# Five staged weight chunks instead of four, eleven converted ones instead of twelve, and three buffers for token rows

## The chip, the cores and the metric

One Trainium2 chip, all 8 cores. Each core computes one of 8 sequences (2048 tokens of 1024 values) through the same layer with the same weights; nothing is exchanged between cores. The metric is the device time of one execution in microseconds, that of the slowest core. The engines of a core are named as in the profile: PE (TensorE matmul), PEld (its weight load), DVE (VectorE), ACT (ScalarE), POOL (GpSimd), SP (SyncE).

## What is computed

A layer norm, then attention and a mixture of experts side by side on its output, both added to the input:

```python
xn = _layernorm(x, axis=-1)
x = x + attention(xn, qkv_w, qkv_b, proj_w, proj_b) + experts(xn, gate_w, gate_b, w1, b1, w2, b2)
# attention: 16 heads of 64; scores = q k^T / 8, softmax, times v, projection by proj_w
# experts: 8 experts, each token goes to its top 2
gate_logits = x @ gate_w + gate_b
topk_vals, topk_idx = jax.lax.top_k(gate_logits, 2)
topk_w = jax.nn.softmax(topk_vals, axis=-1)
h = gelu(einsum('btd,edf->ebtf', x, w1) + b1)        # 1024 -> 4096 per expert
y = einsum('ebtf,efd->ebtd', h, w2) + b2              # 4096 -> 1024
output = einsum('ebtd,bte->btd', y, comb)             # comb: the two weights of each token
```

## The kernel before

It runs in four stages on each core: layer norm with the v product, attention (1024 steps of 128 keys by 512 queries for one head), the projection (16 tiles of 128 tokens), and the experts. Products are in bf16.

The experts' stage gathers the tokens of each expert into blocks of 128; with 8 experts and two per token that is at most 39 blocks (`NB`), in the order of the experts. The 4096 hidden values of an expert are cut into 16 chunks of 256 (`NCK`). A chunk's weights are a tile of 128 x 4096 bf16 (1.05 MB; as f32 in memory 2.1 MB): half of it the first product's, half the second's. For chunk c of block b TensorE makes the first product (L559, 16 matmuls), ScalarE the GELU (L674), and TensorE the second product (L573, 4 matmuls) two chunks later. So every block uses all 16 chunks, and when the expert changes, all 16 have to be loaded.

The chunks reach the on-chip memory in two ways.

- Chunks 0 to 3 (`NALT` = 4) are staged. GpSimd's DMA loads them as f32 and casts on the way into `wnext`, one block ahead, in two halves (`fetch_next`, L1132); VectorE copies `wnext` into `wck` (L1065), the tile that TensorE reads, as soon as the block before has used that chunk. The index list is built so that a load whose expert is the same as for the block before is out of bounds and moves nothing; the instruction and its semaphore are there all the same. The copies are made for every block.
- Chunks 4 to 15 come in six pairs (`NPAIR` = 6) straight into the place of the last block's pair, `wpair`, from a bf16 copy of the weights in memory (`fetch_pair`, L1137). That copy, `ws`, is made by this kernel: 24 DMAs from memory to memory (`convert`, L1086), 4 for each pair, cast f32 to bf16 while attention runs. They need no engine, but go through GpSimd's DMA queue, as do all the weight loads.

GpSimd issues these DMAs in an order written out by hand. During attention: the conversions, the experts' bias rows, and, from step 800, the four staged chunks of block 0 into `wck` (`fetch_first`, L1127). At the end of attention: the token rows of blocks 0 to 2 into `xl` (`load_block`, L1145), pairs 0 to 3 of block 0; after the projection pair 4, after its last stores pair 5, and then the staged chunks of block 1. Then for each block b, while block b-1 runs, at each of its 16 chunks (`done` = 1 to 16, counted by the semaphore `f2_mm`) one thing: the row load for b+2 at 1, halves of staged chunks for b+1 at 2, 3, 4, 5, 7, 9, 11, 13, pairs for b at 6, 8, 10, 12, 14, 16, and the addition of a finished block to the output (`add_block`, L1154) at 15.

TensorE transposes the rows of block b+1 after chunk 8 of block b (L536), and VectorE copies the result to `xT` (L1057). On VectorE's program that copy stands behind the four weight copies for block b+1.

The projection: SyncE loads the input rows of a tile into `xin` (L309, two buffers), TensorE makes the product (L522, with the experts' second bias in L527), VectorE adds the two into `x1o` (L1052), SyncE stores it (L312).

On-chip memory is laid out by hand: places are used again by later stages, so that a load of weights waits until the tensor that lay there is done with. `wpair` 2 and 3 lie where attention's v was, the `xl` rows where f32 weights were staged for casting, 180 KB into the arena.

## Time and profile before

| | us |
|---|---|
| median of 3 runs | 2368.21 (2368.1 to 2376.65) |
| the profiled execution | 2395.38 |
| its span, on the slowest core (core 0) | 2393.8 |
| spans of the cores | 2338.0 to 2393.8 |

| engine of core 0 | busy, us | share |
|---|---|---|
| PE | 2074.2 | 87% |
| ACT | 1136.8 | 47% |
| DVE | 1033.9 | 43% |
| POOL | 813.6 | 34% |

DMA moved 321.51 MB on core 0, 271.43 MB of it through GpSimd's queue. A busy share is an average over four stages; what a change of one stage is worth is read from that stage, from what its waits end on. "Clock" is the share of full speed that was granted to TensorE, whose two levels are 1.2 and 2.4 GHz. The DMA share is the mean busy share of the core's 16 DMA engines. A cast counts with the bytes that it writes.

### The profile page before, as it was taken

How to read it: one execution, taken by the hardware profiler on the slowest of the kernel's cores; microseconds unless marked ns; L12 is line 12 of the kernel's file. 1: busy time of each engine (PE TensorE's matmuls, PEld its weight loads, DVE VectorE, ACT ScalarE, POOL GpSimd, SP SyncE). 2: the span in 40 equal slices, each digit the busy share in tenths (PEclk: the TensorE clock that was granted, in tenths of full speed). 3: DMA queues.
4: the chain of work that ended last, by engine and by line, in shares of the span. 5: the costliest groups of instructions: out<-in, count | busy, mean ns of one | idle time of the engine just before them, and what ended most of it. 6: DMA issues, size and time to landing. Idle time of an engine off the chain costs nothing.

```text
span 2393.8 us, 55916 instructions; the slowest of 8 cores (2338.0 to 2393.8 us)
## 1 busy us (share of the span) xinstructions
PE 2074.2 (87%) x20227; PEld 1311.9 (55%) x20570; DVE 1033.9 (43%) x1147; ACT 1136.8 (47%) x2582; POOL 813.6 (34%) x715
## 2 busy tenths in 40 slices
PE   2778788888888889865899898998989999899997
PEld 1333344444444444431367676776767767676775
DVE  4248978887787888711222222222222222221220
ACT  4546678887888887740023233332323323233332
POOL 2030000001111000010156566565656656565651
PEclk9988799999999998877999999999999999999999
DMA  8899999999999999998748549176572848457211
GB/s 252 135 141 120 122 108 121 109 119 118 114 119 111 109 109 108 111 159 273 251 74 194 142 71 265 29 150 186 113 224 41 237 92 219 108 99 231 36 24 27
DMA packets 129028, 321.51 MB, mean 134 GB/s; under 512 B 67849, under 2 KB 68857, under 8 KB 122626
## 3 DMA queue, kind: packets, MB, share of 16 engines
q0 software_dynamic: 113856, 271.43, 68.4%
q1 hardware_dynamic: 14914, 46.50, 6.7%
q8 instruction: 179, 2.93, 0.5%
q14 instruction: 79, 0.65, 0.1%
HBM read 1063.98 MB, written 134.48 MB: 501 GB/s over the span
## 4 chain that ended last, share of the span: by engine, by line
PE 68%; DMA 14%; issue 8%; ACT 5%; DVE 3%; another core or an unknown queue 1%; SPq 1%; POOL 0%; ACTq 0%; POOLq 0%; DVEq 0%
PE pg L559 20%; PE pg L573 18%; PE pg L401 11%; DMA wpair<-ws,nidx 8%; PE pg L379 5%; PE pg L412 5%; PE pg L368 4%; DMA xin<-x 3%; ACT prob L650 2%; PE pg L333 2%; DMA xring<-x 2%; PE pg L522 1%; DMA wnext<-w,nidx 1%; DVE mqparts L974 1%
## 5 line engine op out<-in xcount | busy, mean ns | idle before, releaser
L674 ACT ACTIVATE hb<-pg,b1k 128x128 bf16<-128x128 f32 x1248 | 381.6, 364 | 814.2 <-PE pg L559 685.8
L974 DVE TENSOR_REDUCE mqparts<-pg 128x2 f32<-128x1024 f32 x512 | 616.0, 1222 | 149.5 <-PE pg L381 137.7
L650 ACT ACTIVATE prob<-pg 128x512 bf16<-128x512 f32 x1024 | 573.0, 595 | 184.4 <-PE pg L412 95.5
L559 PEld LDWEIGHTS pg<-xT,wpair 128*128 128x128 bf16 x7488 | 467.5, 99 | 164.9 <-issue 59.9
L559 PE MATMUL pg<-xT,wpair 128*128 128x128 bf16 x7488 | 508.5, 222 | 46.2 <-DMA wpair<-ws,nidx 40.5
L573 PE MATMUL pg<-wpair,hb 128*128 128x512 bf16 x1717 | 459.5, 385 | 13.5 <-issue 5.5
L401 PE MATMUL pg<-q,k 65*128 65x512 bf16 (+1 forms) x1001 | 395.3, 402 | 84.3 <-ACT prob L650 63.6
L1132 POOL DMA_INDIRECT wnext<-w,nidx x304 | 343.0, 1128 | 246.3 <-PE pg L573 178.1
L1137 POOL DMA_INDIRECT wpair<-ws,nidx x234 | 244.4, 1045 | 306.0 <-issue 176.8
L1070 DVE TENSOR_SCALAR yo<-pg,wslot 128x1024 f32<-128x1024 f32 x39 | 50.1, 1284 | 642.3 <-PE pg L573 600.6
L412 PEld LDWEIGHTS pg<-v_sb,prob 128*128 128x128 bf16 x4096 | 240.4, 101 | 130.1 <-issue 47.2
L412 PE MATMUL pg<-v_sb,prob 128*128 128x65 bf16 x4096 | 273.3, 199 | 8.9 <-issue 3.7
L1065 DVE COPY wck<-wnext 128x4096 bf16<-128x4096 bf16 x152 | 192.9, 1277 | 134.1 <-DMA wnext<-w,nidx 71.7
L573 PEld LDWEIGHTS pg<-wpair,hb 128*128 128x128 bf16 x1872 | 166.2, 99 | 120.9 <-issue 14.0
L379 PE MATMUL pg<-k,q 64*128 64x512 bf16 x512 | 206.6, 404 | 11.7 <-DVE mqparts L974 9.9
L381 PE MATMUL pg<-k,q 64*128 64x512 bf16 x512 | 207.2, 405 | 0.0
L401 PEld LDWEIGHTS pg<-q,k 128*128 128x128 bf16 (+1 forms) x1024 | 100.9, 99 | 188.2 <-issue 183.0
L1086 POOL DMA_DIRECT2D ws<-wp x24 | 17.9, 752 | 475.6 <-issue 417.7
L559 PEld LDWEIGHTS pg<-xT,wck 128*128 128x128 bf16 x2496 | 153.0, 98 | 42.4 <-issue 6.8
L559 PE MATMUL pg<-xT,wck 128*128 128x128 bf16 x2496 | 165.4, 220 | 5.8 <-DVE xT L1057 5.8
L368 PE MATMUL pg<-xnT,wqkbf 128*128 128x512 bf16 x420 | 152.2, 398 | 5.3 <-DVE q L992 2.0
L573 PE MATMUL pg<-wck,hb 128*128 128x512 bf16 x565 | 148.3, 380 | 5.4 <-issue 1.5
(146 smaller groups left out, 1130.2 us busy)
## 6 DMA issues: line engine op xcount, KB each, us to landing
ws<-wp POOLq DMA_DIRECT2D x24, 4096.0 KB, 242.6
xring<-x SPq DMA_DIRECT2D x16, 512.0 KB, 9.2
stg<-wqk SPq DMA_DIRECT2D x16, 512.0 KB, 15.8
xin<-x SPq DMA_DIRECT2D x16, 512.0 KB, 5.6
y<-x1o SPq DMA_DIRECT2D x16, 512.0 KB, 3.1
wnext<-w,nidx POOLq DMA_INDIRECT x304
stg<-wv SPq DMA_DIRECT2D x8, 512.0 KB, 10.0
xn<-xntok SPq DMA_DIRECT2D x16, 256.0 KB, 9.2
```

The costliest lines, as they stand in the source:

```text
L368: ins = e.matmul(bank, wqkbf[q % 2][:, dt * 256 + which * 128:dt * 256 + which * 128 + 128], xnT_r[:, dt, n4 * 512:(n4 + 1) * 512], start= ...
L379: e.matmul(half(n % 2, 1), q0[q % 3][0:64, qt * 128:(qt + 1) * 128], k0[q % 3][0:64, kn * 512:(kn + 1) * 512], start=True, stop=True)
L381: e.matmul(half(n % 2, 0), q1[q % 3][64:128, qt * 128:(qt + 1) * 128], k1[q % 3][64:128, kn * 512:(kn + 1) * 512], start=True, stop=True). ...
L401: e.matmul(half(2, u % 2), kk[q % 3][0:rows, kt * 128:(kt + 1) * 128], qq[q % 3][0:rows, qc * QC:(qc + 1) * QC], start=True, stop=True).th ...
L412: ins = e.matmul(half(3, 0)[:, qt * 65:qt * 65 + 65], prob[u % NPR][:, qt * 128:(qt + 1) * 128], v_sb[:, vo:vo + 65], start=(kt == 0 and q ...
L559: ins = e.matmul(f1[s % NF1][:, f * BT:(f + 1) * BT], chunk(b, c)[:, f * 1024 + dt * 128:f * 1024 + (dt + 1) * 128], xT[b % 2][:, dt * 128 ...
L573: ins = e.matmul(half(2 + b % 2, hh), hb[(s - LAG) % NHB][:, f * BT:(f + 1) * BT], chunk(b, c)[:, w2 + hh * 512:w2 + hh * 512 + 512], star ...
L650: e.activation(prob[u % NPR][:, :], half(2, u % 2), AF.Exp, bias=0.0, scale=1.0 / 8.0).then_inc(sm["exp"])
L674: e.activation(hb[s % NHB][:, f * BT:(f + 1) * BT], f1[s % NF1][:, f * BT:(f + 1) * BT], AF.Gelu, bias=b1k[:, 2 * s + f:2 * s + f + 1], sc ...
L974: e.reduce_max(parts[:, :, qt, kn], pg[n % 2][:, :].rearrange("p (h c) -> p h c", h=2), AX.X).then_inc(sm["red"])
L1132: e.indirect_dma_start(wnext[c][:, k * 2048:(k + 1) * 2048], None, d_we[c][k], bass.IndirectOffsetOnAxis(ap=nidx2[:, b:b + 1], axis=0), bo ...
L1137: e.indirect_dma_start(wpair[p][:, :], None, d_ws[p], bass.IndirectOffsetOnAxis(ap=nidx[:, b:b + 1], axis=0), bounds_check=last, oob_is_er ...
```

## The change

Chunk 4 becomes a staged one (`NALT` = 5, `wnext[4]` and `wck[4]`). Chunks 5 to 14 are five pairs, and chunk 15 is loaded alone into `wlast`, from a bf16 copy `wsl` of its own (2 conversions). There are 22 conversions where there were 24. The row buffers `xl` become three, at another place, where attention's output lay before it was transposed; so the first row loads now wait for the last transposes (`at_tr`). On VectorE the rows of block 1 are copied before the weight copies for block 1.

```diff
-NALT = 4
-NPAIR = (NCK - NALT) // 2
+NALT = 5
+NPAIR = 5
...
-    wnext = [at(f"wnext{c}", [128, 4096], BF16, (140 + 8 * c) * K) for c in range(NALT)]
-    wpair = [at(f"wpair{i}", [128, 8192], BF16, (113, 81, 32, 48, 65, 97)[i] * K) for i in range(NPAIR)]
+    wnext = [at(f"wnext{c}", [128, 4096], BF16, (140, 148, 156, 164, 180)[c] * K) for c in range(NALT)]
+    wlast = at("wlast", [128, 4096], BF16, 40 * K)
+    wpair = [at(f"wpair{i}", [128, 8192], BF16, (113, 81, 48, 65, 97)[i] * K) for i in range(NPAIR)]
...
-    xl = [at(f"xl{i}", [128, 1024], BF16, 180 * K + i * 2 * K) for i in range(4)]
+    xl = [at(f"xl{i}", [128, 1024], BF16, 133 * K + i * 2 * K) for i in range(3)]
...
         spread_block(0)
+        spread_block(1)
         for b in range(NB):
             if b + 1 < NB:
                 for c in range(NALT):
                     e.wait_ge(s_wnext[c], 32 * (b + 1))
                     e.wait_ge(sm["f2_mm"], NCK * b + c + 1)
                     e.tensor_copy(wck[c][:, :], wnext[c][:, :]).then_inc(sm["cp"])
-                spread_block(b + 1)
+                if b >= 1:
+                    spread_block(b + 1)
...
-        for i in range(NCV0, 4 * NPAIR):
+        for i in range(NCV0, 4 * NPAIR + 2):
             convert(i)
...
         e.wait_ge(sm["qk_mm"], 64)
-        for c in range(NALT):
+        for c in range(4):
             e.wait_ge(sm["exp"], 800 + 16 * c)
             fetch_first(c)
         e.wait_ge(sm["dump"], 16 * 6)
         e.wait_ge(sm["cast"], N_END)
-        for b in range(3):
-            load_block(b)
         e.wait_ge(sm["s2_mm"], NU)
         e.wait_ge(sm["av_mm"], NU)
-        for p in range(NPAIR - 2):
+        fetch_first(4)
+        for p in range(3):
             e.wait_ge(s_cv[p], 64)
             fetch_pair(0, p)
+            if p == 0:
+                e.wait_ge(sm["at_tr"], 16)
+                for b in range(3):
+                    load_block(b)
+        e.wait_ge(s_cv[NPAIR], 32)
+        fetch_last(0)
         e.wait_ge(sm["pj_mm"], NT)
...
-        nexts = {2: (0, 0), 3: (0, 1), 4: (1, 0), 5: (1, 1), 7: (2, 0), 9: (2, 1), 11: (3, 0), 13: (3, 1)}
+        nexts = {2: (0, 0), 3: (0, 1), 4: (1, 0), 5: (1, 1), 6: (2, 0), 8: (2, 1), 10: (3, 0), 12: (3, 1),
+                 14: (4, 0), 15: (4, 1)}
+        pairs = {7: 0, 9: 1, 11: 2, 13: 3}
...
+                if done in pairs:
+                    fetch_pair(b, pairs[done])
+                if done == 15:
+                    fetch_pair(b, 4)
+                if done == 16:
+                    fetch_last(b)
                     if b >= 2:
                         add_block(b - 2)
```

What this moves on three queues, word for word from the order of the built programs (line numbers of each file). First GpSimd at the end of attention, from the last staged chunk of block 0 to the last pair of block 0, before:

```order
L1127 DMA wck3_119<-w2_3,nidx 128x2048
L1145 DMA xl0_130<-xn,tid 128x1024
L1145 DMA xl1_131<-xn,tid 128x1024
L1145 DMA xl2_132<-xn,tid 128x1024
L1137 DMA wpair0_124<-ws0,nidx 128x8192
L1137 DMA wpair1_125<-ws1,nidx 128x8192
L1137 DMA wpair2_126<-ws2,nidx 128x8192
L1137 DMA wpair3_127<-ws3,nidx 128x8192
L1137 DMA wpair4_128<-ws4,nidx 128x8192
L1137 DMA wpair5_129<-ws5,nidx 128x8192
```

And now:

```order
L1138 DMA wck3_119<-w2_3,nidx 128x2048
L1138 DMA wck4_120<-w1_4,nidx 128x2048
L1138 DMA wck4_120<-w2_4,nidx 128x2048
L1148 DMA wpair0_127<-ws0,nidx 128x8192
L1161 DMA xl0_132<-xn,tid 128x1024
L1161 DMA xl1_133<-xn,tid 128x1024
L1161 DMA xl2_134<-xn,tid 128x1024
L1148 DMA wpair1_128<-ws1,nidx 128x8192
L1148 DMA wpair2_129<-ws2,nidx 128x8192
L1154 DMA wlast_126<-wsl,nidx 128x4096
L1148 DMA wpair3_130<-ws3,nidx 128x8192
L1148 DMA wpair4_131<-ws4,nidx 128x8192
```

The row loads went behind the first pair, the fifth staged chunk came in ahead of it, and ahead of the projection's end (which the last two pairs wait for) there are three pairs and the last chunk where there were four pairs.

Second, GpSimd within a block of the experts' stage, from the last chunks of the block before the one that is running (the pairs of a block and the add) to the first pair of the next, before:

```order
L1132 DMA wnext3_123<-w2_3,nidx2 128x2048
L1137 DMA wpair4_128<-ws4,nidx 128x8192
L1154 DMA y<-yo0_142,tid 2176x1024
L1137 DMA wpair5_129<-ws5,nidx 128x8192
L1145 DMA xl1_131<-xn,tid 128x1024
L1132 DMA wnext0_120<-w1_0,nidx2 128x2048
L1132 DMA wnext0_120<-w2_0,nidx2 128x2048
L1132 DMA wnext1_121<-w1_1,nidx2 128x2048
L1132 DMA wnext1_121<-w2_1,nidx2 128x2048
L1137 DMA wpair0_124<-ws0,nidx 128x8192
```

And now:

```order
L1143 DMA wnext4_125<-w2_4,nidx2 128x2048
L1148 DMA wpair4_131<-ws4,nidx 128x8192
L1154 DMA wlast_126<-wsl,nidx 128x4096
L1170 DMA y<-yo0_143,tid 2176x1024
L1161 DMA xl2_134<-xn,tid 128x1024
L1143 DMA wnext0_121<-w1_0,nidx2 128x2048
L1143 DMA wnext0_121<-w2_0,nidx2 128x2048
L1143 DMA wnext1_122<-w1_1,nidx2 128x2048
L1143 DMA wnext1_122<-w2_1,nidx2 128x2048
L1143 DMA wnext2_123<-w1_2,nidx2 128x2048
L1148 DMA wpair0_127<-ws0,nidx 128x8192
```

One more staged half stands ahead of the first pair, and the add went behind the last weights. A whole block has 18 of these instructions where it had 16.

Third, VectorE at the start of the experts' stage (`xT0` and `xT1`: rows of blocks 0 and 1; the copies into `wck` are those for block 1; `yo0`: block 0's result), before:

```order
L1057 COPY xT0_144<-pg1 128x1024
L1065 COPY wck0_116<-wnext0_120 128x4096
L1065 COPY wck1_117<-wnext1_121 128x4096
L1065 COPY wck2_118<-wnext2_122 128x4096
L1065 COPY wck3_119<-wnext3_123 128x4096
L1057 COPY xT1_145<-pg1 128x1024
L1070 TENSOR_SCALAR yo0_142<-pg2,wslot 128x1024
```

And now:

```order
L1062 COPY xT0_145<-pg1 128x1024
L1062 COPY xT1_146<-pg1 128x1024
L1071 COPY wck0_116<-wnext0_121 128x4096
L1071 COPY wck1_117<-wnext1_122 128x4096
L1071 COPY wck2_118<-wnext2_123 128x4096
L1071 COPY wck3_119<-wnext3_124 128x4096
L1071 COPY wck4_120<-wnext4_125 128x4096
L1077 TENSOR_SCALAR yo0_143<-pg2,wslot 128x1024
```

Block 1's rows moved ahead of the copies; in later blocks the rows still stand behind them, and there are five.

## Rows read from the trace of the kernel before

**Rows 1.** Span and mean granted TensorE clock, two cores.
```profile
core 0: 2393.8 us, clock 0.948
core 1: 2384.6 us, clock 0.958
```

**Rows 2.** Timeline of GpSimd, core 0: start us, length us, what, [idle before].
```profile
418.97 2.97 POOL L1086 DMA_DIRECT2D ws<-wp  x4 [159.96 <-issue]
```

**Rows 3.** Stretches of core 0; the last three columns are clock, DMA share, GB/s.
```profile
400.00:500.00 100.00, 87.48 (x815) 46.76 (x829) 80.33 (x89) 82.35 (x146) 2.97 (x4) 1.00 1.00 116
...
1000.00:1050.00 50.00, 40.67 (x365) 24.66 (x368) 13.40 (x23) 40.66 (x70) 2.61 (x3) 0.83 1.01 136
1052.00:1090.00 38.00, 19.71 (x78) 7.13 (x80) 6.57 (x8) 1.02 (x1) 4.99 (x4) 0.78 1.03 195
1090.00:1130.00 40.00, 16.84 (x53) 5.53 (x54) 3.67 (x3) 0.00 (x0) 0.00 (x0) 0.70 0.95 315
...
1196.00:1220.00 24.00, 21.46 (x208) 14.90 (x210) 3.68 (x3) 7.38 (x24) 7.41 (x8) 0.86 1.02 167
```

**Rows 4.** Timeline of TensorE, core 0, at the end of attention.
```profile
1050.76 0.54 PE L412 MATMUL pg<-v_sb,prob 128*128 128x65 bf16 x12
```

**Rows 5.** Timeline of VectorE, core 0, in the projection.
```profile
1076.74 1.23 DVE L1052 TENSOR_TENSOR x1o<-pg,xin 128x1024 f32<-128x1024 f32 x1 [20.13 <-DMA xin<-x]
...
1101.45 1.23 DVE L1052 TENSOR_TENSOR x1o<-pg,xin 128x1024 f32<-128x1024 f32 x1 [18.92 <-DMA xin<-x]
...
1143.03 1.23 DVE L1052 TENSOR_TENSOR x1o<-pg,xin 128x1024 f32<-128x1024 f32 x1 [4.65 <-PE pg L527]
...
1177.43 1.23 DVE L1052 TENSOR_TENSOR x1o<-pg,xin 128x1024 f32<-128x1024 f32 x1 [3.08 <-PE pg L527]
```

**Rows 6.** The projection's sums on core 5: durations in ns, first and last start.
```profile
L1052 DVE TENSOR_TENSOR x1o<-pg,xin x16: 1223/1224/1225, 1051.9 to 1173.6; 128x1024 f32<-128x1024 f32 x16
```

**Rows 7.** Timeline of TensorE, core 0, at the first and last expert change.
```profile
1333.87 1.05 PE L559 MATMUL pg<-xT,wpair 128*128 128x128 bf16 x16 [0.63 <-DMA wpair<-ws,nidx]
...
1335.62 1.06 PE L559 MATMUL pg<-xT,wpair 128*128 128x128 bf16 x16
...
1343.33 1.86 PE L559 MATMUL pg<-xT,wpair 128*128 128x128 bf16 x16 [5.79 <-DMA wpair<-ws,nidx]
...
1346.70 1.91 PE L559 MATMUL pg<-xT,wpair 128*128 128x128 bf16 x16
...
1349.71 0.50 PE L559 MATMUL pg<-xT,wck 128*128 128x128 bf16 x6
...
2201.99 1.32 PE L559 MATMUL pg<-xT,wpair 128*128 128x128 bf16 x16 [3.85 <-DMA wpair<-ws,nidx]
```

**Rows 8.** Waits on core 0 after 1050 us: total us, times, longest.
```profile
PE pg L559 <- DMA wpair<-ws,nidx: 40.5, 13, 5.9
```

**Rows 9.** The same wait on core 1.
```profile
PE pg L559 <- DMA wpair<-ws,nidx: 19.7, 8, 4.2
```

**Rows 10.** A stretch of core 0 behind the first change, as rows 3.
```profile
1345.00:1350.00 5.00, 4.78 (x31) 3.09 (x31) 0.00 (x0) 1.32 (x4) 0.98 (x1) 0.57 0.03 2
```

**Rows 11.** Timeline of TensorE, core 0: block 1's first chunk.
```profile
1223.25 1.87 PE L559 MATMUL pg<-xT,wck 128*128 128x128 bf16 x16 [4.72 <-DVE xT L1057]
```

**Rows 12.** Timeline of GpSimd, core 0, around the first change.
```profile
1298.17 0.99 POOL L1137 DMA_INDIRECT wpair<-ws,nidx  x1 [0.30 <-issue]
...
1319.42 2.42 POOL L1145 DMA_INDIRECT xl<-xn,tid  x1 [0.31 <-issue]
```

**Rows 13.** Stretches of core 0 ahead of the first change, as rows 3.
```profile
1292.00:1294.00 2.00, 2.00 (x24) 1.38 (x22) 1.47 (x2) 0.62 (x2) 1.70 (x2) 1.00 0.59 162
1294.00:1296.00 2.00, 1.95 (x22) 1.38 (x21) 0.41 (x1) 0.62 (x2) 1.70 (x2) 1.00 0.08 7
```

**Rows 14.** Two blocks without loads, core 0: PE, PEld, DVE, ACT, POOL busy, then as rows 3.
```profile
1548.06:1576.12 28.06, 27.67 (x321) 20.72 (x326) 6.88 (x6) 9.60 (x32) 17.07 (x16) 1.00 0.27 44
...
1380.06:1408.12 28.06, 27.28 (x313) 20.09 (x317) 6.92 (x6) 8.74 (x28) 19.48 (x16) 1.00 0.21 30
```

**Rows 15.** Timeline of VectorE, core 0, around the first change.
```profile
1318.73 1.40 DVE L1065 COPY wck<-wnext 128x4096 bf16<-128x4096 bf16 x1 [0.53 <-PE pg L573]
```

49 lines of the change are left out of this document (29 added, 20 removed).

## The prediction

> **What bounds the kernel now.** I read the cores first, then DMA and TensorE by stretches, then who waits for whom, then single instructions at the places that wait. Core 0 is the slowest, core 1 is 9.2 us behind it [rows 1]. Two things hold TensorE up, and both are weights on their way.
>
> The first is the projection. GpSimd's DMA queue carries the 24 conversions of expert weights. GpSimd fills it and then stands until places are free: it waited 160 us for four places until 419 us [rows 2], some 40 us for each. A conversion writes 1024x2048 bf16, 4.19 MB; at 116 GB/s [rows 3] that is 36 us. All that is issued later stands behind them: first the staged chunks of block 0, then four pairs (8.4 MB). Attention's last product on core 0 stands at 1050.76 us [rows 4], and the DMA engines stay full to 1130 us (shares 1.01, 1.03 and 0.95) [rows 3]. The projection needs an x row tile per step, and in that crowd a tile comes late: the first, third and eighth sums of VectorE start at 1076.74, 1101.45 and 1143.03 us, and then they run on at 4.3 us each to the sixteenth at 1177.43 [rows 5]. Sixteen at that pace are 69 us; they took 127 from attention's end. Core 5's first sum is 25 us earlier than core 0's, and its last is at 1173.6 [rows 5, 6]: the DMA backlog, not attention, sets when this stage ends.
>
> The second is each change of expert, seven on core 0. The twelve pair-loaded chunks start when the old pairs come free and do not arrive in time: TensorE waits 0.63 us and then 5.79 us at the last two pairs [rows 7], 40.5 us in 13 waits over the run on core 0 [rows 8] and 19.7 us in 8 waits on core 1 [rows 9]. After such a wait the granted clock is down, 0.57 over five us [rows 10], so mostly at 1.2 and not at 2.4 GHz: two chunks take 1343.33 to 1349.71, 6.4 us, where the slot before was 1.75 [rows 7]. That is another 2.9 us.
>
> **The change part by part.** *Two conversions fewer.* They take 2 x 36 to 2 x 40 us from the queue, take 76. On core 0 the last conversion ends near 1056 us: of the bytes moved from 1052 to 1130 us (38 x 195 and 40 x 315, 20.0 MB) the pairs, the token rows, the four staged chunks, and the x tiles and y stores account for all but some 0.7 MB, which is 6 us of converting. It will end near 980, and the four staged chunks, 4.2 MB at the 167 GB/s of the later staged loads [rows 3], land by 1006. The queue is then empty until attention ends. What comes after is the fifth staged chunk (1.05 MB at 167, 6 us), three pairs, the last chunk and three row tiles: 8.1 MB. Pairs and row tiles now take 1090 to 1130 for 9.2 MB beside the x tiles, 230 GB/s; so 8.1 MB take 35 us, and the burst runs from 1054 to 1095. The first two sums stay where they are, since they meet the same crowd; the third comes at about 1096, and thirteen more at 4.3 us end at 1152. **Minus 25 us.** Bounds: 12, if the burst is served like 1052 to 1090 (195 GB/s with everything in it); 40, if it hardly disturbs the x tiles, as on a core whose attention ends earlier and whose burst ends earlier with it. The fifth chunk's two loads and the row tiles moved behind the first pair cost three or five issues of 1 to 1.3 us, all long before block 0 begins; the new wait for the last transposes ahead of the row tiles has only two pairs and the last chunk queued behind it, and is met when attention's last transposes are, 2 us after its last product. The new wait for the last chunk's conversions, with the later pairs behind it, is long met, as they end near 980.
>
> *Block 1.* TensorE waits 4.72 us for block 1's rows [rows 11], since their copy stands behind four weight copies, and these behind their loads. With the rows first, chunk 0 runs after the first weight copy, but a fifth chunk, 6.3 us of load, has to come, and chunk 4 is wanted only 7 us after chunk 0. The stall moves from the rows to the weights. GpSimd's staged loads for block 2 wait for the weight copies, as before, and block 1's pairs queue behind them, as before. **0 us**, between 4 gained and 5 lost.
>
> *Changes of expert.* Pair loads shrink from 12 to 11 MB. The twelve take from the end of the issue at 1299.2 [rows 12] to 1343.1, 3.65 us per MB: minus 3.6. The first pair is now issued after the seventh chunk instead of the sixth, plus 1.75, and GpSimd comes to it late: from the 15th chunk on it has a staged load, a pair, the last chunk, the y add, a row load and five staged loads; at 0.99 + 0.30 us each, 1.9 for the add, 2.4 for the row load and some 1.5 for the stretching below, that is 15.9 us against 8 slots of 1.75, 14.0. It was 0.7 late before, so plus 1.2. The last chunk is wanted one slot later, minus 1.75. Together minus 2.4; with no lag minus 3.6, with a lag of three us more none. I take 2.2 a change. All seven stalls are longer (the shortest is 3.85 [rows 7]), so seven changes give **minus 15 us** on core 0. What is left sits ahead of chunk 13 rather than at the end. Half of the seven clock falls may go with it, **minus 9** (0 to 18). On core 1, in proportion to 19.7 of 40.5, minus 7 and minus 4.
>
> *A fifth staged chunk per change* costs 6.3 us of DMA in the block before. The four staged chunks now drain at about 1293.3 (share 0.59, then 0.08 [rows 13]), five us before the first pair's issue at 1298.17 [rows 12] and eight before where that will be; the fifth just fits. Each us over comes off the gain, seven times.
>
> *One more copy and two more issues per block.* VectorE works 7 of 28 us [rows 14]; the copy is hidden there. The y add goes behind the last chunk, one slot later: VectorE needs its buffer a block after that. Of three row buffers the one to be loaded was transposed half a block before, so that wait costs nothing. It costs GpSimd time: the row load beside a copy took 2.42 us, that copy starts at 1318.73 [rows 12, 15], where an issue alone takes 0.99. So one issue per block is stretched by up to 1.4 us, which is in the lag above. The Trainium skill, "SBUF — State Buffer", section "SBUF: two separate sides", says why this would be: while VectorE copies through two ports, GpSimd cannot write the descriptors of its DMAs. By that rule the fifth copy takes up to 7 x 1.3 = 9 us back, which would make the sum 2332; the rows agree in kind.
>
> **The sum.** Core 0: 2393.8 - 25 - 15 - 9 = 2345. Core 1: 2384.6 - 25 - 11 = 2349, so it becomes the slowest. The profiled execution, 2395.4, falls by 45 to about 2350; it lay 27 us above the median of the runs shown, and the work removed is the same there, so 2368.2 - 45 gives **2323 us**.
>
> **Rivals.** *Projection alone* (A): the fifth chunk's load and GpSimd's lag eat the gain at the changes. For it: only eight us of room for 6.3 us of load, with eight cores reading at once. Then 25 us go, 2343. *All of it* (B): the runs shown are ruled by a core that gains 40 at the projection and loses its clock falls too; 40 + 15 + 18 = 73, 2295. For it: core 5's last sum. *The change does not shorten the backlog* (C): if the conversions had ended well before attention, the crowd would be pairs alone and the burst 12 MB against 9. Against it: the DMA engines show no pause between 1000 and 1130 us [rows 3]. Then only some 8 us at the changes are left, 2360. *GpSimd becomes the bound* (D, slower): a block without loads has 16 issues, 19.48 us busy [rows 14] and 16 gaps of 0.30, 24.3 of 28.06 us. Eighteen make 26.9 and, with a fifth stretched issue, 28.3. TensorE needs each pair's semaphore even where nothing is loaded, so past 28.06 every us costs 38 blocks one. From 28.7 on it eats the projection's 25; at 29.7 a block it costs 62 - 25, 2405. Against it: the other block shows 17.07 us busy, which makes 25.9, and the lag is caught up between chunks 7 and 13, where one issue stands per slot.
>
> **Chances.** Forecast 0.60, A 0.16, B 0.11, C 0.06, D 0.07. The range, 2286 to 2350, takes in A and the forecast with all but the worst of its bounds, and B with 9 us below it, for cores whose attention ends still earlier. A measurement of this kernel tells 0.5%, 12 us, from no change: faster than 2356 holds the forecast, A and B, 0.87; C is the same, 0.06; D slower, 0.07.
>
> **What would show it.** Right: 22 conversions; a DMA share well under 1 somewhere between 1000 and 1050 us; the third sum within 45 us of attention's end and the sixteenth near 1150 on core 0; waits on pairs and on the last chunk near 25 us in all on core 0; a first wait at chunk 13. Wrong: a DMA share of 1 up to 1130; a wait of TensorE for the fifth staged chunk in later blocks; GpSimd with no idle time in blocks without loads; the stall at a change no shorter than 5.8 us on average.

## The result: slower, though the gains that were forecast are there

| | before | after |
|---|---|---|
| median of the runs of the set, us | 2372.43 (2368.1 to 2385.71) | 2417.61 (2408.23 to 2466.66) |
| profiled execution, us (longest core's span) | 2395.4 (2393.8) | 2421.99 (2420.3) |
| ratio of the runs, 95% interval | 1 | 1.0168 (1.0102 to 1.0233) |

The changed kernel is 1.7% slower; 2323 us was forecast. In some executions one die runs at a lower granted clock, or the time is over 1.5% above the kernel's shortest; ratios leave these out, and where a profiled execution was such a one (b_fours, a_m8, a_mruns and ctl_after below) only its stalls are used. The cores of the kernel after, as for before in [rows 1], two of each die:

```profile
core 0: 2401.3 us, clock 0.960
core 1: 2420.3 us, clock 0.966
...
core 4: 2266.3 us, clock 0.972
core 5: 2275.0 us, clock 0.974
...
die 0 (median of its cores): 2397.1 us, clock 0.967
die 1 (median of its cores): 2284.5 us, clock 0.973
```

The two dies have parted. Cores 4 to 7 stood at 2338.0, 2371.2, 2388.2 and 2378.5 us before and end at 2266.3, 2275.0, 2294.0 and 2304.3: 72 to 96 us sooner. Cores 0 to 3 gained nothing in sum. The granted clock is much the same on both dies and is not what parts them.

**The projection** gained what was forecast, and more. Stretches of core 0, columns as in [rows 3], whose first three they answer:

```profile
1000.00:1050.00 50.00, 33.43 (x285) 19.29 (x283) 7.92 (x14) 27.06 (x45) 9.93 (x9) 0.77 0.36 92
1052.00:1090.00 38.00, 26.61 (x100) 9.28 (x99) 7.35 (x6) 0.00 (x0) 0.00 (x0) 0.82 0.90 312
1090.00:1130.00 40.00, 40.00 (x169) 14.80 (x169) 11.02 (x9) 0.00 (x0) 0.00 (x0) 1.00 0.70 241
```

The DMA share from 1000 to 1050 us is 0.36 where it was 1.01: the backlog is gone before attention ends. Attention's last product, and the first, third and sixteenth sums of VectorE, which answer to [rows 4] and [rows 5]:

```profile
1033.36 0.55 PE L417 MATMUL pg<-v_sb,prob 128*128 128x65 bf16 x12
```
```profile
1054.16 1.23 DVE L1057 TENSOR_TENSOR x1o<-pg,xin 128x1024 f32<-128x1024 f32 x1 [14.94 <-DMA xin<-x]
...
1075.44 1.23 DVE L1057 TENSOR_TENSOR x1o<-pg,xin 128x1024 f32<-128x1024 f32 x1 [15.61 <-DMA xin<-x]
...
1131.53 1.22 DVE L1057 TENSOR_TENSOR x1o<-pg,xin 128x1024 f32<-128x1024 f32 x1 [3.08 <-PE pg L532]
```

The last sum comes 45.9 us earlier on core 0 (1177.43 to 1131.53), 17.4 of which attention itself had gained by its end. On the eight cores it comes 42 to 63 us earlier. From the fourth sum on they run at 4.3 us or a little less, as forecast.

**The experts' stage** holds the loss. What TensorE waited for from 1050 us on (us in total, times, longest), first core 1, then core 4; they answer to [rows 8] and [rows 9]:

```profile
PE pg L564 <- issue: 82.6, 121, 3.1
PE pg L578 <- issue: 24.6, 43, 1.3
...
PE pg L564 <- DMA wpair<-ws,nidx: 0.4, 1, 0.4
```
```profile
PE pg L564 <- DVE wck L1071: 9.1, 3, 4.1
...
PE pg L564 <- DMA wpair<-ws,nidx: 1.0, 2, 0.8
PE pg L578 <- issue: 0.2, 1, 0.2
```

The waits on pairs are nearly gone on both (19.7 us before on core 1). In their place core 1 has 107 us of "issue": TensorE stands still, and nothing that the profile shows is what it waits for. Cores 0 to 3 have 78.6, 107.2, 69.2 and 83.0 us of it, cores 4 to 7 0.2 at most. Before, it was 12.4, 23.5, 5.5 and 15.1 us on cores 0 to 3, again from 1050 us on, and none on core 4. The rows were there to be read in the trace of before, and the prediction did not use them; here is core 1 of the kernel before, from 1240 to 2390 us:

```profile
PE pg L559 <- issue: 11.1, 19, 1.1
PE pg L573 <- issue: 6.1, 11, 1.0
```

Where does it stand still? Core 1 of the kernel after, TensorE and then GpSimd (start, length, what, idle before it):

```profile
1512.69 1.12 PE L564 MATMUL pg<-xT,wck 128*128 128x128 bf16 x16
1513.65 1.03 PE L578 MATMUL pg<-wck,hb 128*128 128x512 bf16 x4
1515.07 0.33 PE L564 MATMUL pg<-xT,wck 128*128 128x128 bf16 x3 [0.40 <-issue]
1516.54 0.89 PE L564 MATMUL pg<-xT,wck 128*128 128x128 bf16 x13 [1.14 <-issue]
```
```profile
1509.25 0.98 POOL L1143 DMA_INDIRECT wnext<-w,nidx  x1 [1.67 <-PE pg L578]
1510.50 0.99 POOL L1143 DMA_INDIRECT wnext<-w,nidx  x1 [0.27 <-issue]
1511.76 0.99 POOL L1148 DMA_INDIRECT wpair<-ws,nidx  x1 [0.27 <-issue]
1513.03 0.99 POOL L1154 DMA_INDIRECT wlast<-wsl,nidx  x1 [0.27 <-issue]
1514.28 1.61 POOL L1170 DMA_INDIRECT y<-yo,tid  x1 [0.27 <-issue]
```

The stall of 1.14 us lies between the third and the fourth of sixteen products of one group, which have no wait between them, and it comes behind five indirect DMAs that GpSimd started 1.26 us apart. This pair of rows gave the theory that the experiments test. To see whether it holds throughout, I took each whole us of the stage on a core, counted the indirect DMAs that GpSimd had started in the 6 us before it, and summed the stalls over 0.1 us by the count at their start (from 1240 to 2380 us). What stands here is stall per us of time spent at that count:

```
kernel, cores            2 or fewer   3       4       5
after, 0 to 3            0.000        0.007   0.117   0.320
after, 4 to 7            0.000        0.000   0.000   0.000
```

On cores 0 to 3 it is nothing at two, a tenth of the time at four, a third at five. Cores 4 to 7 spent 2257 us at four and 372 at five without one stall.

### The profile page after: what moved, and what is told of

Read it like the earlier page. It is cut to its first block, busy times and chain, and to the rows that moved or that the text cites. A ratio compares the mean times of both kernels' runs of the same rounds, so it can differ in the third digit from the quotient of the medians.

```text
span 2420.3 us, 56564 instructions; the slowest of 8 cores (2266.3 to 2420.3 us)
## 1 busy us (share of the span) xinstructions
PE 2113.9 (87%) x20570; PEld 1309.3 (54%) x20570; DVE 1072.4 (44%) x1185; ACT 1126.3 (47%) x2582; POOL 899.1 (37%) x791
## 4 chain that ended last, share of the span: by engine, by line
PE 79%; issue 9%; ACT 4%; DMA 4%; DVE 3%; SPq 0%; another core or an unknown queue 0%; DVEq 0%; ACTq 0%; POOLq 0%; POOL 0%
PE pg L564 24%; PE pg L578 23%; PE pg L406 11%; PE pg L384 5%; PE pg L417 5%; PE pg L373 5%; PE pg L527 2%; ACT prob L655 2%; PE pg L338 2%; DMA xring<-x 2%; DVE mqparts L979 1%; DMA wpair<-ws,nidx 1%; DMA xin<-x 1%; PE pg L541 1%; ACT q L624 1%
## 5 line engine op out<-in xcount | busy, mean ns | idle before, releaser
L1143 POOL DMA_INDIRECT wnext<-w,nidx x380 | 425.2, 1119 | 249.5 <-PE pg L578 143.1
L564 PEld LDWEIGHTS pg<-xT,wpair 128*128 128x128 bf16 x6240 | 389.1, 99 | 136.5 <-issue 47.2
L564 PE MATMUL pg<-xT,wpair 128*128 128x128 bf16 x6240 | 429.3, 221 | 32.3 <-issue 31.3
L406 PE MATMUL pg<-q,k 128*128 128x512 bf16 (+1 forms) x1024 | 393.5, 391 | 50.8 <-ACT prob L655 39.0
L578 PE MATMUL pg<-wpair,hb 128*128 128x512 bf16 x1560 | 406.9, 381 | 16.1 <-issue 15.5
L1071 DVE COPY wck<-wnext 128x4096 bf16<-128x4096 bf16 x190 | 231.1, 1245 | 201.2 <-PE pg L578 80.9
L1148 POOL DMA_INDIRECT wpair<-ws,nidx x195 | 195.9, 1004 | 230.0 <-PE pg L578 96.3
L564 PE MATMUL pg<-xT,wck 128*128 128x128 bf16 x3120 | 224.2, 222 | 52.7 <-issue 51.3
L564 PEld LDWEIGHTS pg<-xT,wck 128*128 128x128 bf16 x3120 | 197.3, 99 | 108.2 <-issue 64.0
L578 PE MATMUL pg<-wck,hb 128*128 128x512 bf16 x780 | 210.9, 393 | 8.0 <-issue 6.6
## 6 DMA issues: line engine op xcount, KB each, us to landing
stg<-wqk SPq DMA_DIRECT2D x16, 512.0 KB, 17.4
```

The lines of the kernel that those rows point to most:

```text
L406: e.matmul(half(2, u % 2), kk[q % 3][0:rows, kt * 128:(kt + 1) * 128], qq[q % 3][0:rows, qc * QC:(qc + 1) * QC], start=True, stop=True).th ...
L564: ins = e.matmul(f1[s % NF1][:, f * BT:(f + 1) * BT], chunk(b, c)[:, f * 1024 + dt * 128:f * 1024 + (dt + 1) * 128], xT[b % 2][:, dt * 128 ...
L578: ins = e.matmul(half(2 + b % 2, hh), hb[(s - LAG) % NHB][:, f * BT:(f + 1) * BT], chunk(b, c)[:, w2 + hh * 512:w2 + hh * 512 + 512], star ...
L1071: e.tensor_copy(wck[c][:, :], wnext[c][:, :]).then_inc(sm["cp"])
L1143: e.indirect_dma_start(wnext[c][:, k * 2048:(k + 1) * 2048], None, d_we[c][k], bass.IndirectOffsetOnAxis(ap=nidx2[:, b:b + 1], axis=0), bo ...
```

## The experiments

The theory: GpSimd's indirect loads, started close together, hold TensorE up on the cores of one die. The rivals: the new DRAM tensors or the fifth VectorE copy; a slower supply on this die that weight waits had hidden before; and, once the first runs were in, several answers to what it is about an issue. All kernels ran on five more chips.

All runs in one table; stall is the "issue" idle of TensorE from 1200 us on in us a core, in the one execution of each that was profiled; "shortest" is the shortest of its executions, and ratios, where there are any, are to the kernel before on the same chip.

| chip | run | issues a block | stall, the die that stalls | other die, most | shortest, us | ratio (95%) |
|---|---|---|---|---|---|---|
| I | a_merged | 13 | 0.8, 0.2, 0, 0.9 | 0.2 | 2305.8 | 0.9635 (0.9585 to 0.9686) |
| I | b_extra | 18 | 42, 66, 46, 82 | 0.9 | 2450.7 | 1.0293 (1.0229 to 1.0357) |
| I | b_fours | 16 | 98, 121, 32, 48 | 1.5 | 2444.0 | |
| I | b_copy | 16 | 42, 56, 2, 22 | 0.7 | 2393.9 | 1.0064 (0.9979 to 1.0148) |
| II | b_merged | 12 | 1, 3, 1, 0 | 0.9 | 2369.5 | |
| II | a_merged_2 | 13 | 3, 8, 10, 14 | 0.7 | 2305.0 | 0.9647 (0.9606 to 0.9689) |
| II | a_m128 | 18 | 49, 73, 66, 86 | 0.2 | 2397.3 | 1.0107 (1.0038 to 1.0177) |
| II | a_m8 | 18 | 57, 79, 132, 145 | 0.2 | 2409.7 | |
| III | a_mruns | 13 | 13, 37, 18, 49 | 0 | 2366.4 | 0.9968 (0.9909 to 1.0027) |
| III | a_even | 18 | 43, 62, 45, 64 | 40 | 2391.1 | 1.0106 (0.9989 to 1.0223) |
| III | a_mset | 13 | 9, 21, 1, 0 | 0.2 | 2302.9 | 0.9752 (0.9597 to 0.9907) |
| III | ctl_before | 16 | 27, 40, 2, 5 | 0.4 | 2367.7 | 1.0005 (0.9921 to 1.0088) |
| IV | ctl_after | 18 | 63, 86, 54, 70 | 0 | 2395.9 | |
| IV | a_mspaced | 13 | 1, 1, 3, 0 | 0.2 | 2309.5 | 0.9711 (0.964 to 0.9783) |
| IV | a_mwaits | 13 | 1, 3, 2, 3 | 1.1 | 2304.7 | 0.9707 (0.9656 to 0.9757) |
| IV | a_msync | 13 | 0, 0, 34, 41 | 0 | 2322.5 | |
| V | a_waits | 18 | 66, 77, 66, 75 | 16 | 2422.6 | |
| V | a_msync3 | 13 | 3, 3, 1, 2 | 8 | 2323.0 | 0.9799 (0.976 to 0.9838) |

The die that stalls is cores 4 to 7 on chips I, II and IV and cores 0 to 3 on III and V, and on the chip of the first traces.

**Fewer issues.** Each staged chunk comes by one load instead of two halves, the same bytes:

```diff
-        def fetch_next(b, c, k):
-            e.indirect_dma_start(wnext[c][:, k * 2048:(k + 1) * 2048], None, d_we[c][k],
+        def fetch_next(b, c):
+            e.indirect_dma_start(wnext[c][:, :], None, d_we[c],
...
-        nexts = {2: (0, 0), 3: (0, 1), 4: (1, 0), 5: (1, 1), 6: (2, 0), 8: (2, 1), 10: (3, 0), 12: (3, 1),
-                 14: (4, 0), 15: (4, 1)}
+        nexts = {2: 0, 4: 1, 6: 2, 10: 3, 14: 4}
```

> The changed kernel with each staged chunk loaded by one issue instead of two halves: 13 issues a block on GpSimd instead of 18, the same bytes. Theory 1 (TensorE's instruction supply on cores 0 to 3 starves where GpSimd starts indirect loads close together; in the changed kernel no stall where 2 issues or fewer started in the last 6 us, 0.10 to 0.15 us of stall per us where 4 did): 13 issues in 28 us are one in 2.2 us, so the idle time put down to issue in the experts' stage falls from 65 to 106 us on cores 0 to 3 to under 10 us, their blocks come down to 28.5 to 29 us as on cores 4 to 7, and the time to 2290 to 2330 us. Rival 2 (the new tensors in DRAM, or the fifth VectorE copy): both are still there, so 2400 to 2425 us. Rival 3 (the weight waits hid a supply that is slower on these cores in any case): 2390 to 2425 us.

It came as theory 1 had it. Waits of TensorE on core 7 of a_merged, the slowest core:

```profile
PE pg L564 <- DMA wpair<-ws,nidx: 23.0, 16, 3.2
PE pg L564 <- issue: 0.9, 2, 0.4
```

And 60 us of core 4, a core of the die that stalls on this chip (columns as in [rows 14], with us first):

```profile
1500.00:1560.00 60.00, 60.00 (x695) 44.30 (x694) 17.65 (x15) 20.66 (x66) 35.11 (x28) 1.00 0.89 187
```

TensorE is busy for all of it with 28 GpSimd issues in it; core 1 of the changed kernel was busy for 54.80 of the same 60 us. The tensors and the copy are still there, so they are not the cause, and the weight waits are as short as in the changed kernel, so they hid nothing. **This version is faster than both kernels**, by 3.65% against before.

**Two issues added to the kernel before**, and nothing else of the change:

```diff
+                if done in (14, 15) and b + 1 < NB:
+                    fetch_spare(b + 1, done - 14)
```

> The kernel before with two more indirect loads a block (into spare room, never read, with the index of the staged loads, so nearly all of them skipped), at the places of the changed kernel's fifth chunk (done 14 and 15); tensors, copies, conversions unchanged. Theory 1: 18 issues a block with four in a row at done 14 to 16, so instruction stalls of TensorE on cores 0 to 3 rise from 6 to 17 us to 30 to 60 us and the time by 20 to 45 us, to 2390 to 2415; cores 4 to 7 show none. Rival 2 and rival 3: within 8 us of before, stalls as before.

Waits of TensorE on core 7 and, behind it, core 0 of b_extra:

```profile
PE pg L561 <- issue: 60.7, 115, 1.2
PE pg L575 <- issue: 21.4, 32, 1.1
```
```profile
PE pg L561 <- DMA wpair<-ws,nidx: 47.4, 14, 6.1
...
PE pg L575 <- issue: 0.9, 4, 0.2
```

The stalls are made by two loads that bring hardly a byte, and the time rises by 2.9%, more than the 20 to 45 us expected. They fall on this chip on cores 4 to 7, where the changed kernel's first trace had none. The changed kernel itself has them on cores 4 to 7 of chip IV (ctl_after): the die goes with the chip, not with the kernel.

**The kernel before, its issues held back to fours:**

```diff
-                e.wait_ge(sm["f2_mm"], NCK * (b - 1) + done)
+                if done % 4 == 1 or done == 2:
+                    e.wait_ge(sm["f2_mm"], NCK * (b - 1) + (done + 3) // 4 * 4)
```

> The kernel before with its 16 issues a block held back and sent in fours (at done 4, 8, 12 and 16), none added. Theory 1 in the form that closeness counts: runs of four at 1.26 us, so 40 us of instruction stall or more on cores 0 to 3 (before: 6 to 17), 2395 to 2440 us; cores 4 to 7 show none, and at the changes of expert up to 5 us more wait for pairs on all cores. Theory 1 in the form that only the number counts: stalls as before, at most the 5 us at each of seven changes. Rival 2 and rival 3: the same as that.

Stalls of 98 and 121 us on cores 4 and 5, about twice those of b_copy on the same chip, though this execution took 2507 us and the shortest 2444.0, so the size is not safe. The cores of the other die have waits on pairs of 50 to 60 us where b_copy has 27 to 32, so 3 to 4 us more at each of seven changes, within the 5 expected.

**A fifth copy and three unused tensors in the kernel before:**

```diff
+    d_un = [nc.dram_tensor(f"un{i}", [E * 128, 4096], F32, kind="ExternalInput").ap() for i in range(2)]
+    d_unb = nc.dram_tensor("unb", [E * 128, 4096], BF16).ap()
...
+                e.wait_ge(sm["cp"], NALT * (b + 1))
+                e.tensor_copy(spare[:, :], wck[NALT - 1][:, 0:3584]).then_inc(sm["spare"])
```

> The kernel before with a fifth VectorE copy a block (128x3584, into spare room, never read) and three unused tensors in DRAM of the sizes of the new ones; issues unchanged. Theory 1: stalls as before (6 to 17 us on cores 0 to 3), time within 8 us of before. Rival 2: the stalls of the changed kernel on cores 0 to 3, 65 us or more, and 2410 to 2440 us. Rival 3: as before.

The time is as before (0.6%, the interval holds 1), so rival 2 cannot carry the loss. But two cores had 42 and 56 us of stall, over what theory 1 and rival 3 said and under rival 2; ctl_before below shows that the unchanged kernel has up to 40 us on some chips.

**The kernel before, merged in the same way**, beside the merged changed kernel on one chip; the edit is that of a_merged with `nexts = {2: 0, 4: 1, 7: 2, 11: 3}`.

> The kernel before with each of its four staged chunks loaded by one issue instead of two halves: 12 issues a block instead of 16, nothing else of the change. Theory 1: instruction stalls on all cores under 5 us; the waits on pairs at the changes of expert and the late end of the projection stay, so about 2345 to 2365 us, and what stands between this run and the changed kernel merged in the same way (2309) is what the change itself is worth without its stalls, 35 to 55 us. A rival (the merge shortens the loads themselves and would help the kernel before as much): within 10 us of the changed kernel merged.

> The changed kernel with merged staged loads once more, beside the three others of this set on the same chip: 2300 to 2320 us, instruction stalls under 5 us on every core, whichever die of this chip is the one that stalls.

b_merged has hardly any stall (2.8 us at most), and it keeps the rest: core 0 waits on pairs for 32.2 us, and its last sum comes at 1167.2 us. Shortest against shortest the change is worth 2369.5 - 2305.0 = 64.5 us here, more than the 35 to 55 expected. The merge alone does nothing for the kernel before (shortest 2364.9 on this chip). The gain needs both. The stalls of a_merged_2 reached 14 us on one core, where under 5 were expected.

**What about an issue is it?** Five more loads a block behind the staged ones of the merged kernel, of 128 rows, then of 8:

```diff
+        def fetch_spare(b, c):
...
+            e.indirect_dma_start(spare[c][:, :], None, d_b1r,
+                                 bass.IndirectOffsetOnAxis(ap=nidx2[0:8, b:b + 1], axis=0),
...
+        spares = {3: 0, 5: 1, 8: 2, 12: 3, 15: 4}
```

> The changed kernel merged (13 issues a block), with five more indirect loads a block right behind the staged ones, of 128 rows each into spare room that nobody reads, with the index of the staged loads, so skipped in most blocks (128 bytes a row where not): 18 issues a block again, without the bytes of the second halves. Theory 1: the stalls of the changed kernel come back on one die, 50 us or more on its cores, 2380 to 2440 us. A rival (it is the bytes of the separate halves or their places, not the issues): 2300 to 2320 us.

> As the run before, but the five more loads have 8 rows each instead of 128: 18 issues a block, with 13 x 128 + 40 rows instead of 18 x 128. If the number of issues starves TensorE, the stalls are as with 128 rows (50 us or more, 2380 to 2440 us); if it is the rows (a skipped row still leaves a packet of its own), they are as in the merged kernel, under 5 us, and 2300 to 2325 us.

Core 5 in both, first with 128 rows, then with 8:

```profile
PE pg L566 <- issue: 56.8, 98, 1.5
PE pg L580 <- issue: 16.5, 37, 0.9
```
```profile
PE pg L566 <- issue: 59.2, 111, 1.3
PE pg L580 <- issue: 19.6, 37, 1.1
```

The rows that a load lists make no difference: 73 and 79 us. The remark in what I expected, that a skipped row still leaves a packet of its own, does not hold: on core 5 both runs have 5920 packets more in GpSimd's queue than a_merged_2 (100848 against 94928), 32 for each of 185 loads, whether it lists 128 rows or 8. So the bytes that a load moves are not the cause; its start, with the 32 packets that come with it, is. (Cores 6 and 7 of a_m8, 132 and 145 us, had the lowest clocks, 0.960 and 0.954, and are left aside.)

**Closeness or number?** First 13 issues in runs, then 18 spread over the block:

```diff
+                hold = 6 if done <= 6 else 11 if done <= 11 else 16
-                e.wait_ge(sm["f2_mm"], NCK * (b - 1) + done)
+                e.wait_ge(sm["f2_mm"], NCK * (b - 1) + hold)
```
```diff
+        plan = ((2, "x"), (4, (0, 0)), (6, (0, 1)), (7, (1, 0)), (9, (1, 1)), (11, (2, 0)), (13, (2, 1)),
+                (14, 0), (16, (3, 0)), (18, 1), (20, (3, 1)), (22, 2), (23, (4, 0)), (25, (4, 1)),
+                (27, 3), (29, "y"), (30, 4), (32, "w"))
...
+                done = NCK * (b - 1) + half_step // 2
+                if half_step % 2:
+                    e.wait_ge(sm["f1_mm"], done + LAG + 1)
```

> The changed kernel merged, its 13 issues a block held back and sent in runs of four, four and five (at done 6, 11 and 16), none added. If issues starve TensorE only where they follow each other closely (each 1.26 us behind the last; stall per us in the trace of the changed kernel 0.10 to 0.15 where 4 started in the last 6 us, 0.3 to 0.5 where 5 did): about 0.85 us a block from the fours and 0.4 from the five, 25 to 60 us of stall on the cores of the die that stalls, and 2330 to 2370 us. If the number in a block decides: stalls under 12 us as merged, and only later loads, 2305 to 2330 us.

> The changed kernel with its 18 issues a block, but spread evenly over the block (one every 0.9 or 1.75 us, by waits on the first and the second products in turn), so that no more than two stand close. If closeness alone decides: stalls on the die that stalls fall from 60 to 105 us to under 25 us, 2310 to 2350 us. If the number in a block decides (18 in 28 us are 3.9 in every 6 us): 50 us or more of stall, 2380 to 2430 us.

Core 3 of a_mruns, with only 13 issues, and core 1 of a_even:

```profile
PE pg L564 <- issue: 44.3, 78, 1.4
PE pg L564 <- DMA wpair<-ws,nidx: 30.1, 17, 4.3
PE pg L578 <- issue: 4.5, 11, 0.6
```
```profile
PE pg L564 <- issue: 40.8, 72, 1.8
PE pg L578 <- issue: 20.2, 37, 1.1
```

Runs bring stalls back with 13 issues, so the number alone does not decide. The other half of the question stays open, since a_even did not get its spread. Its places stand 0.9 or 1.75 us apart and an issue takes 1.26 us with its gap, so issues still came one straight behind the other. GpSimd on core 1 of a_even:

```profile
1540.51 0.99 POOL L1143 DMA_INDIRECT wnext<-w,nidx  x1 [0.27 <-issue]
1541.77 0.99 POOL L1143 DMA_INDIRECT wnext<-w,nidx  x1 [0.27 <-PE pg L564]
1543.03 0.99 POOL L1143 DMA_INDIRECT wnext<-w,nidx  x1 [0.27 <-issue]
1544.29 0.99 POOL L1143 DMA_INDIRECT wnext<-w,nidx  x1 [0.27 <-issue]
1545.54 1.00 POOL L1148 DMA_INDIRECT wpair<-ws,nidx  x1 [0.27 <-issue]
```

The same count as above, on the die that stalls of each run, and for the kernel before on the chip of the first traces:

```
kernel, cores            3       4       5
before, 0 to 3           0.003   0.020
ctl_after, 4 to 7        0.008   0.117   0.293
a_m128, 4 to 7           0.008   0.114   0.351
a_m8, 4 and 5            0.005   0.122   0.289
b_extra, 4 to 7          0.005   0.104   0.124
a_mruns, 0 to 3          0.008   0.135
a_even, 0 to 3           0.002   0.095   0.195
a_waits, 0 to 3          0.009   0.142   0.306
ctl_before, 0 and 1      0.022   0.061
b_copy, 4 and 5          0.036   0.088
b_fours, 4 and 5         0.053   0.282   0.184
```

Seven of these runs agree within 0.095 to 0.142 at four issues. But the count does not explain the two kernels that this document compares. On cores 0 to 3 of one chip the kernel before spent 29% of the stage at four or five (1337 of 4560 us) and the changed kernel 41% (1886), yet the one lost 0.020 us per us at four and the other 0.117. What parts them is how many issues follow each other without a pause. Take an issue as part of a run when it starts less than 1.5 us behind the one before. The first column is the number of issues a core that were fourth or later in a run, the others are stall per us while the last issue, at most 2.5 us old, was third, fourth, or fifth and later (1240 to 2260 us):

```
kernel, cores          issues    3       4       5 and later
before, 0 to 3           10      0.015   0.190
after, 0 to 3            80      0.014   0.153   0.524
ctl_after, 4 to 7        78      0.025   0.158   0.481
a_m128, 4 to 7           85      0.016   0.136   0.477
a_m8, 4 and 5            90      0.018   0.156   0.467
b_extra, 4 to 7          67      0.008   0.149   0.378
a_mruns, 0 to 3          61      0.005   0.151
a_even, 0 to 3           83      0.012   0.143   0.412
a_waits, 0 to 3          57      0.017   0.411   0.417
b_fours, 4 and 5         77      0.085   0.427
ctl_before, 0 and 1      11      0.074   0.425
b_copy, 4 and 5           8      0.126   0.421
a_merged, 4 to 7          1      0.000
a_mspaced, 4 to 7         0
```

This holds the kernel before and the changed one together: where a run gets to its fourth issue both lose much the same (the kernel before over 95 us in all), and the changed kernel has eight times as many such issues. The merged kernel has one a core. It is not the whole: ctl_before and b_copy have most of their stall in shorter runs, and the two cores of a_msync below have 38 us of it with one such issue each. Whether 18 issues with a real pause after every third would stall, no run shows.

**Other work on GpSimd** at the same five places, three memsets each:

```diff
+                if done in spares and b + 1 < NB:
+                    for _ in range(3):
+                        fill(spare[:, :], 0.0)
```

> The changed kernel merged (13 issues a block), with three memsets of 128x256 on GpSimd at each of the five places where the runs with five more loads had an issue (into spare room). If the start of an indirect load is what starves TensorE: no stalls over those of the merged kernel (under 25 us on any core), 2300 to 2330 us. If any further work or any more instructions on GpSimd do it: 40 us or more on one die, 2360 to 2440 us.

21 us at most, as the first of the two had it: a busy GpSimd is not enough. Whether the 9 and 21 us on two cores come from the memsets or from this chip's merged kernel, which was not run there, is open.

**The two kernels, unchanged:**

> The kernel before, unchanged, for its trace on the chip of this set. By theory 1 its 16 issues a block leave some stall on one die, less than with 18: 5 to 60 us on the four cores of one die (the kernel before took 2365 to 2530 us on the last two chips, more than its stalls of 6 to 17 us in the first trace would give), and none on the other die. A rival (stalls only with the change): none on either die.

> The changed kernel, unchanged, on the chip of this set, beside its merged forms: 2405 to 2450 us, 50 to 130 us of instruction stall on the cores of one die, so 90 to 130 us more than the merged form with spaced issues.

The kernel before stalls 2 to 40 us on one die, as expected; it loses to its own issues on some chips, too. The changed kernel had 54 to 86 us; its shortest run, 2395.9 us where 2405 or more was expected, is 86 to 91 us behind a_mspaced and a_mwaits on the same chip.

**13 issues, evenly spaced**, in the manner of a_even:

```diff
+        plan = ((2, "x"), (4, "n0"), (7, "n1"), (10, "n2"), (12, "y"), (15, 0), (17, "n3"), (20, 1), (22, 2),
+                (25, "n4"), (27, 3), (30, 4), (32, "w"))
```

> The changed kernel merged, its 13 issues a block spaced evenly (one every 1.75 or 2.6 us, by waits on the first and second products in turn), so that at most 3 start in any 6 us. In the traces so far the stall per us is 0.00 to 0.03 where 3 started in the last 6 us and 0.05 to 0.28 where 4 did, on every kernel. Theory 1: stalls under 8 us on every core (merged: up to 14 us), 2295 to 2315 us. If closeness below four does not matter: as merged, 2305 to 2325 us.

No stall above 3.2 us. The time is no better than a_merged's: pairs are issued later, and cores wait for them 11 to 30 us.

**Is it TensorE's instructions that run short?** Eight fulfilled waits more a step, in the merged and then in the changed kernel:

```diff
+                for _ in range(4):
+                    e.wait_ge(sm["pj_ev"], NT)
                 for f in range(2):
                     for dt in range(ND):
...
+                for _ in range(4):
+                    e.wait_ge(sm["pj_ev"], NT)
                 for f in range(2):
                     w2 = 2048 + f * 1024
```

> The changed kernel merged, with eight more waits a step on TensorE, all long fulfilled: 831 instructions a block instead of 703, the products and GpSimd's 13 issues unchanged. If what starves is the supply of TensorE's instructions (GpSimd's issues slow the supply, TensorE's appetite is the other side), 18% more appetite brings stalls back on one die at 13 issues: 40 us or more on its cores above those of the other die, 2350 to 2420 us. If the stall lies elsewhere (in the reading of operands, in what a product waits for), the added waits cost the same on both dies, and the difference between the dies stays under 20 us.

> The changed kernel (18 issues a block, staged halves separate) with eight more waits a step on TensorE, all long fulfilled: 831 instructions a block instead of 703. The merged kernel bore them without stalls; here supply is short already. If TensorE lacks instructions by their number, the stalls of the changed kernel on the die that stalls (54 to 105 us a core) rise to 120 us or more, 2470 us or more. If what is held up does not go by the number of instructions: 50 to 110 us as without them, 2390 to 2440 us.

Core 1 of a_waits:

```profile
PE pg L566 <- issue: 58.9, 104, 1.3
PE pg L582 <- issue: 17.9, 40, 1.2
```

18% more instructions change nothing, with 13 issues (at most 3.1 us) or with 18 (66 to 77 us). That TensorE lacks instructions by their number, which is how I had first put it, falls.

**Transfers started by SyncE**, five a block of 8 rows, then fifteen:

```diff
+        for b in range(1, NB - 1):
+            for c in range(NALT):
+                e.wait_ge(sm["f2_mm"], NCK * (b - 1) + (3, 5, 8, 12, 15)[c])
...
+                e.dma_start(spare[c][:, :], d_b1r[0:8, :]).then_inc(s_spare[c], 16)
```

> The changed kernel merged, with five more transfers a block of 8 rows of 128 bytes, issued by SyncE instead of GpSimd, at the places where the runs with five more loads had theirs: 18 transfers a block, 13 of them from GpSimd. If it is GpSimd's way of issuing that starves TensorE: as merged, stalls under 25 us, 2300 to 2330 us. If any transfer started does it: stalls of 50 us or more on one die, 2380 to 2440 us.

> The changed kernel merged (13 issues a block on GpSimd), with 15 small transfers a block from SyncE (8 rows of 64 bytes, one at each of done 1 to 15) instead of the 5 that left 34 and 41 us of stall on two cores of one die and none on the others. If transfers that SyncE starts count like those of GpSimd (28 in all): 100 us or more on all four cores of one die, 2430 us or more. If they count for less: 30 to 100 us. If those two cores' stalls had another reason: under 25 us, 2300 to 2330 us.

Five left 34 and 41 us on two cores, between the two sizes expected; fifteen on the next chip left 8.1 at most, and 3.1 on the die that stalls there. So SyncE's transfers do not do what GpSimd's do, and the two cores of a_msync stay unexplained.

## Why the prediction was wrong, by its own steps

- **Two conversions fewer**, minus 25 us: the mechanism was right, the size too small. Core 0 gained 45.9 and the eight cores 42 to 63, all of them more than the upper bound of 40. Three of the rows that I named came: 22 conversions, a share of 0.36, the third sum 42 us behind attention's end; the last sum came at 1131.5 instead of 1152. From attention's end to the last sum core 0 took 28.5 us less, close to the 25. The rest is attention's end, which I had left where it was without a reason: it moved 10 to 26 us forward on cores 0 to 3 (17.4 on core 0) and by 7 us at most, either way, on cores 4 to 7, whose projection took 47 to 55 us less.
- **Block 1**, 0 us: the rows do come first, and the stall did move to the weights, on cores 4 and 5 9.1 and 8.8 us on wck, with 1.1 and 1.0 left on xT, where 16.1 and 19.1 had been waits on xT. Blocks 0 and 1 together took 1.3, 8.5, 5.5 and 5.1 us less on cores 4 to 7, mostly more than the bound of 4.
- **Changes of expert**, minus 15 and minus 9 us: some 25 us of waits on pairs were to be left on core 0. On the die without stalls there are 1.0, 4.1, 25.7 and 22.5 us where 13.7, 31.3, 43.6 and 35.7 had been, so 13 to 27 less against the 15, and all blocks of core 4 but block 1 (42.9, with the waits for staged weights) take 28.5 to 29.5 us, changes included. The issues that I counted into GpSimd's lag add up to 16.1 us, not 15.9, which changes nothing. On core 6 the first wait of a change is at chunk 11 (0.4 to 1.8 us) and the longer one at chunk 13, where one was forecast. Core 0's 3.6 us prove nothing, since a TensorE that stalls gives its loads time.
- **The fifth copy** is hidden, as forecast: the median block from block 1 on takes 28.55 us on cores 4 to 7 in both kernels (not the 28.06 of the prediction's block without loads). On cores 0 to 3 it takes 28.6 to 29.4 before and 31.1 to 32.3 after, which is the next step.
- **Two more issues per block** is the step that failed. I priced them as GpSimd's time (0.99 and 0.30 us each, inside the lag) and found that they fit. They did fit: GpSimd never became the bound. What was not on the list is that issues started one straight behind the other hold up TensorE itself, on four of eight cores, 69 to 107 us of it. The kernel is as slow as its slowest core, so a gain on one die counted for nothing.
- **The sum** without that step: a_merged has all of the change at 13 issues, 2309.5 us in the median of its set against 2323 forecast, and 64.5 us below b_merged against 45. That lies between forecast and rival B (all of it, 73). Cores 4 to 7 of the changed kernel gained 72 to 96, as much as B or more. So the gains themselves were larger than the 45 forecast.
- **The rivals.** D came nearest in time (2405), by another mechanism: it wanted TensorE to wait for GpSimd's loads, and core 1 waited 0.4 us for them. The slow side held 7 chances in 100, and the range ended at 2350.
- **The rule of the two sides of SBUF** that the prediction weighed (the Trainium skill, "SBUF — State Buffer", section "SBUF: two separate sides"): beside the run of copies from 1516.72 us on core 1 a staged load's issue takes 2.18 us instead of 0.99, so the trace agrees in kind. Its 9 us do not appear where TensorE does not stall: core 4 waited 1.0 us on pairs.

What remains open is what an issue of GpSimd takes from TensorE, and why on one die only. The Trainium skill, "Runtime: NRT & Kernel Launch", section "Instruction fetch mechanics", says that an engine fetches its instructions page by page through a DMA queue of its own, mostly hidden. The traces hold such transfers, packets of 16384 bytes in a queue named instruction. Core 1 of the changed kernel and, behind it, of a_waits (packets, MB, share of 16 engines' span):

```profile
q8 instruction: 180, 2.95, 0.5%
```
```profile
q8 instruction: 199, 3.26, 0.6%
```

TensorE ran 46041 instructions in the first, 256 to a packet. If a late packet were what it waits for, the stalls would stand at one place in every 256 instructions. They do not: on cores 0, 1 and 3 the 377 stalls over 0.15 us from 1240 to 2380 us fall on the four quarters of 256 with 92, 91, 87 and 107. Nor do they gather around the transfers: on cores 0 to 3 the stall per us is 0.047 in the two us from a transfer's start, 0.076, 0.074, 0.065 and 0.052 in the next pairs of us, and 0.04 later. A transfer takes 0.96 to 0.99 us in the median on these cores and 0.93 to 0.96 on cores 4 to 7, which have no stalls. And a_waits, with 19 packets more, has 66 to 77 us of stall, no more than the changed kernel. So late pages are not the cause.

## What to carry to other kernels

Count how many loads GpSimd starts without a pause, not only how long it is busy: here, on one die, TensorE lost 0.14 us per us or more behind the fourth indirect DMA of a run, and behind the third mostly next to nothing. Make loads large and few, leave pauses between them, and when one is added, merge another. In the profile look at "issue" idle of the bound engine on each core, by die, before counting an off-path engine's new work as free.

## What the hardware showed that I had not expected

- TensorE stalls inside a group of products without any wait, where GpSimd starts indirect DMAs 1.26 us apart: 0.14 to 0.19 us of stall per us behind the fourth of a run in eight runs, 0.41 to 0.43 in four others. It does so on one die of each of six chips and hardly on the other (up to 40 us in a_even, under 16 elsewhere). Which die differs from chip to chip.
- An indirect load that skips all its rows, or has 8 of them, holds TensorE up as much as one of 128 (79 and 73 us on core 5). Fifteen small transfers of SyncE a block do not (8.1 us at most), though five of them on another chip left 34 and 41 us on two cores, unexplained.
